# Moving nine dense bursts of a gather-paced kernel to other cycles

## What was changed

In a middle group, no burst begins in cycles 14, 15, 18 and 19 any more, and none as a second burst in cycle 20: nine bursts fewer in cycles 14 to 20. Cycles 23 and 41 get a second burst. Cycles 36 to 39 and 52 to 54 get a "third" burst, which runs whole at the end of the cycle: on TensorE `cross` and `gather_up` one behind the other, ahead of the second burst's `cross` and of the next scores; on VectorE gate and addition one behind the other at the end of the cycle. The number of bursts stays 64. The plans of the first and the last group stay as they were.

```diff
--- before.py
+++ after.py
@@ -63,6 +63,7 @@
 DENSE_SOFT = {20: 0, 36: 1}
 PREP = {21: 0, 37: 1}
 FIRST_SCATTER = 22
+THIRDS = (36, 37, 38, 39, 52, 53, 54)
 LAST_SCATTER = FIRST_SCATTER + len(DENSE) * SETS // 2
 
 
@@ -90,7 +91,7 @@
                 place += 1
 
 
-        self.first, self.second = {}, {}
+        self.first, self.second, self.third = {}, {}, {}
         if not last:
             for c in range(FIRST_SCATTER, LAST_SCATTER):
                 self.first[c] = ("sets", 2 * (c - FIRST_SCATTER))
@@ -100,8 +101,11 @@
             i = 0
             for c in range(self.cycles - 1):
                 busy = c in self.first
-                if not busy and i < BURSTS:
+                if not busy and i < BURSTS and c not in DENSE_LISTS:
                     self.first[c] = ("burst", i)
+                    i += 1
+                if c in THIRDS and not last and i < BURSTS:
+                    self.third[c] = ("burst", i)
                     i += 1
                 if c not in self.second and i < BURSTS and self.may_second(c, busy):
                     self.second[c] = ("burst", i)
@@ -118,7 +122,8 @@
         self.held, holder = {}, None
         for c in range(self.cycles):
             kind, i = self.first.get(c, (None, 0))
-            for piece in ((kind, i), (kind, i + 1) if kind == "sets" else (None, 0), self.second.get(c, (None, 0))):
+            for piece in ((kind, i), (kind, i + 1) if kind == "sets" else (None, 0), self.third.get(c, (None, 0)),
+                          self.second.get(c, (None, 0))):
                 if piece[0] in ("burst", "sets", "turn"):
                     self.held[piece] = holder
                     holder = (piece[0], piece[1] + 1)
@@ -126,7 +131,9 @@
     def may_second(self, c, busy):
         if self.last:
             return c not in self.front and c < self.cycles - 4
-        return c % 2 == 0 or c < FIRST_SCATTER or c in (39, 51, 53)
+        if c < FIRST_SCATTER:
+            return c not in DENSE_LISTS and c < 18
+        return c % 2 == 0 or c in (23, 39, 41, 51, 53)
 
 
 class Count:
@@ -414,6 +421,8 @@
                             load_next(q, i)
                         if kind == "sets" and i % 4 == 2:
                             store_set(q, i // 4)
+                    if c in plan.third:
+                        load_next(q, plan.third[c][1])
                     if c and c % CHUNKS == 0:
                         store(q, plan, c // CHUNKS - 1)
                 store(q, plan, len(plan.tiles) - 1)
@@ -794,6 +803,9 @@
                 dense_done(q, plan, c)
                 if st in MLP_AT:
                     project(m, MLP_AT[st])
+                if c in plan.third:
+                    cross(q, plan, plan.third[c][1])
+                    gather_up(q, plan.third[c][1])
                 second_begun(q, plan, c)
                 next_scores(q, plan, c + 1)
 
@@ -1017,6 +1029,8 @@
                 if st == ATTN_AT:
                     copy_num(m)
                 dense_done(q, plan, c)
+                if c in plan.third:
+                    gelu_burst(q, plan.third[c][1])
                 second_begun(q, plan, c)
 
             def cycles(q, plan):
@@ -1500,6 +1514,9 @@
                     add_mlp(m, MLP_AT[st])
                 if not plan.last and c in DENSE_COPY:
                     keep_dense(q, plan, DENSE_COPY[c])
+                if c in plan.third:
+                    gate_burst(q, plan.third[c][1])
+                    add_burst(q, plan.third[c][1])
                 if c in plan.extra:
                     _, _, g, ch, place = plan.lists[c]
                     pairs(q, place + CHUNKS, best, expert[:, g % 2, :], ch)
```

## The computation

```python
qh = (q_tok @ Wq.T + bq).reshape(-1, 8, 2, 64)
sub_scores = jnp.einsum('nhcf,hcef->nhce', qh, keys)          # 8 heads, 2 halves, 128 keys
s, idx = jax.lax.top_k(sub_scores, 8)
all_scores = (s[:, :, 0, :, None] + s[:, :, 1, None, :]).reshape(-1, 8, 64)
all_idx = (idx[:, :, 0, :, None] * 128 + idx[:, :, 1, None, :]).reshape(-1, 8, 64)
best_s, best_pos = jax.lax.top_k(all_scores, 8)
indices = jnp.take_along_axis(all_idx, best_pos, axis=-1)     # 64 of 16384 experts per token
x = jnp.einsum('nd,nhkd->nhk', q_tok, w_down_embed[indices])
vals = jax.nn.gelu(x) * jax.nn.softmax(best_s, axis=-1)
out = jnp.einsum('nhk,nhkd->nd', vals, w_up_embed[indices])
```

## Baseline

| | |
|---|---|
| time, median of 3 | 9878.04 us (9876.87 to 9879.82) |
| profiled execution, its own time | 9866.41 us |
| span in the profile | 9864.7 us |
| TensorE matmul busy | 7934.2 us, 80% |
| VectorE busy | 7566.4 us, 77% |
| GpSimd busy | 7137.6 us, 72% |
| ScalarE busy | 4991.6 us, 51% |
| mean granted TensorE clock | 0.866 |

### One profiled run, no edit

One profiled execution on the slowest core, in us unless ns is written; L12 is line 12 of the kernel. 1 busy time (PEld: TensorE's weight loads), 2 busy tenths in 40 slices (PEclk: granted clock), 3 DMA queues, 4 the chain that ended last, 5 costly groups with the idle time before them and its releaser, 6 DMA issues.

```text
span 9864.7 us, 145574 instructions
## 1 busy us (share of the span) xinstructions
PE 7934.2 (80%) x31102; PEld 5703.4 (58%) x31102; DVE 7566.4 (77%) x40087; ACT 4991.6 (51%) x9601; POOL 7137.6 (72%) x7318
## 2 busy tenths in 40 slices
PE   8788868888788788887888878888779888778752
PEld 6556546656566565664666655666556665456530
DVE  3678877888777887788877888778877788777775
ACT  3445445555455455554555545555445555445431
POOL 0777777677776777777776767777777677777777
PEclk7889879889888898888998988998889898888875
DMA  1334445545554445544555444554455544554543
GB/s 31 106 106 130 134 137 152 138 131 148 151 149 136 133 143 156 144 134 135 146 156 139 137 138 143 155 144 137 138 147 154 135 140 140 144 137 132 139 136 100
DMA packets 982822, 1338.76 MB, mean 136 GB/s; under 512 B 598929, under 2 KB 730386, under 8 KB 967186
## 3 DMA queue, kind: packets, MB, share of 16 engines
q0 software_dynamic: 350208, 956.77, 34.6%
q1 hardware_dynamic: 631698, 372.24, 13.5%
HBM read 1202.62 MB, written 125.83 MB: 135 GB/s over the span
## 4 chain that ended last, share of the span: by engine, by line
PE 30%; POOL 25%; DVE 17%; issue 11%; ACT 4%; DMA 1%; DVEq 0%; POOLq 0%; ACTq 0%; SPq 0%
POOL ring L471 25%; PE bank_a L543 4%; DVE ring L1362 4%; PE bank_c L543 3%; PE bank_u L664 3%; PE bank_c L575 2%; PE bank_s L630 2%; PE bank_d L703 2%; PE bank_d L685 2%; PE bank_a L584 2%; PE bank_d L693 2%; PE bank_b L584 2%; PE bank_a L575 1%; PE bank_b L555 1%; DVE acc L1390 1%
## 5 line engine op out<-in xcount | busy, mean ns | idle before, releaser
L471 POOL DMA_INDIRECT ring<-in_experts,expert x7296 | 7135.1, 978 | 2710.6 <-issue 2395.8
L1362 DVE CUSTOM_DVE_ANT_0 ring<-ring,tok 128x128 f32<-128x128 f32 x7296 | 1615.7, 287 | 365.0 <-DMA ring<-in_experts,expert 344.7
L664 PE MATMUL bank_u<-ring,ident 128*128 128x512 f32 x1824 | 1103.9, 697 | 201.7 <-ACT ring L930 141.7
L930 ACT ACTIVATE ring<-ring,val 128x128 f32<-128x128 f32 x3648 | 1147.6, 390 | 88.6 <-DVE val L1381 88.6
L920 ACT ACTIVATE tanh<-tanh_in 128x16 f32<-128x16 f32 x456 | 98.3, 216 | 2115.2 <-DVE tanh_in L1370 2115.2
L1390 DVE SCALAR_TENSOR_TENSOR acc<-ring,val,acc 128x128 f32<-128x128 f32 x3192 | 904.0, 346 | 18.5 <-DVE val L1381 5.5
L543 PE MATMUL bank_a<-h,dw 128*128 128x256 f32 x3584 | 887.4, 401 | 0.0
L685 PE MATMUL bank_d<-dense_q,down 128*128 128x256 f32 x1792 | 592.6, 462 | 334.0 <-DVE dense_acc L1319 248.4
L703 PE MATMUL bank_d<-hot_a,hot_b 128*128 128x256 f32 x1792 | 600.9, 468 | 313.8 <-DVE hot_b L1295 244.6
L543 PE MATMUL bank_c<-h,dw 128*128 128x256 f32 x3584 | 816.0, 379 | 0.0
L543 PEld LDWEIGHTS bank_a<-h,dw 128*128 128x128 f32 x3584 | 691.6, 199 | 158.5 <-issue 65.7
(11 more groups left out here) (205 smaller groups left out, 14891.5 us busy)
## 6 DMA issues: line engine op xcount, KB each, us to landing
ring<-in_experts,expert POOLq DMA_INDIRECT x7296
masks_d<-staged SPq DMA_DIRECT2D x112, 1024.0 KB, 4.7
mask<-masks_d SPq DMA_DIRECT2D x224, 512.0 KB
down<-in_down_t SPq DMA_DIRECT2D x448, 128.0 KB
up<-in_up_b SPq DMA_DIRECT2D x448, 128.0 KB
out<-outt SPq DMA_DIRECT2D x114, 64.0 KB
xin<-in_x SPq DMA_DIRECT2D x32, 200.0 KB
w<-in_w SPq DMA_DIRECT2D x2, 1536.0 KB
```

The lines of the kernel that those rows point to most:

```text
L471: pool.indirect_dma_start(ring[:, slot % RING, k, :], None, t["experts"], bass.IndirectOffsetOnAxis(ap=expert[:, g % 2, col:col + 1], axis=0),
L664: mm(bank_u[:, :].rearrange("p (k d) -> p k d", d=DIM), ident[:, :], ring[:, slot % RING, ON_DVE:TOPK, DIM:2 * DIM], start=(head == 0), st ...
L930: last = activate(up_row, up_row, ACT.Copy, scale=val[:, pair % 2, col:col + 1])
L1362: s = step(v.tensor_tensor_reduce(ring[:, r, k, 0:DIM], ring[:, r, k, 0:DIM], tok[:, g % 2, 0:DIM], 1.0, 0.0, ALU.mult, ALU.add, d[:, col: ...
```

## Forecast, written ahead of the run

The prediction took GpSimd's gathers to bound the six middle groups; -24 + 3 + 12 + 2 = -7 us per group, times six about -42 us, gave 9836 us, range 9765 to 9925.

## On the chip

The kernel now needs 0.88% more time.

The changed kernel takes 9963.44 us (median of 4, 9957.45 to 9972.59), the kernel before 9877.46 us (median of 4, 9873.29 to 9879.82): ratio 1.0088, 95% interval 1.0071 to 1.0106. It is 86 us slower; 42 us faster were forecast, and the time lies above the range.

A forecast was written before the change was run, and what follows sets the result against it.

The forecast's parts named there:

- What sets the pace: Six middle groups: gathers set the pace, 896 needing about 1125 of 1197.3 us, leaving some 70 us of GpSimd standing still.
- What the nine bursts give back: Cycles 14, 15 and 18 to 20 of a middle group: moving nine bursts out removes 24 us of standstill.
- The price of 3.2 us a burst: VectorE's cost per burst: 0.69 + 0.41 us of work and 2.1 us waiting for TensorE; nine are 29 us.
- What a third burst costs VectorE: Seven bursts run whole at the ends of cycles 36 to 39 and 52 to 54: 4 us of VectorE each.
- the way to the other side: Third bursts hold VectorE 6 us or more, costing more than cycles 14 to 20 give back; slower had chance 0.25.
- How much of it is lost: Cycles 36 to 39: VectorE already busy 19.9 of 21.4 us, so about 12 of 16 us are lost.
- Cycles 52 to 55: Third bursts in cycles 52 to 54: VectorE's 8.1 us wait for gathered rows hides most of 12 us; 2 charged.
- The two added second bursts: Second bursts at cycles 23 and 41: about 3 us lost at 23, where the ring is full, nothing at 41.
- First and last group unchanged: Outside the six middle groups: the first and last group stay unchanged, adding nothing to the forecast.

## Review

### Why the prediction was wrong

The prediction forecast 42 us less and the kernel became 86 us slower (9963.4 against 9877.5 us, ratio 1.0088). The main cause: seven bursts a group that run whole at the end of a cycle. VectorE runs in program order, and such a burst makes it wait twice: once for TensorE's first product and ScalarE's gelu, once for TensorE's second product. In cycles 36 to 39 of each middle group four of them lengthen a stretch of 66.9 us to 86.6 us; in these cycles the two waits are 15.0 us and the gates and additions themselves 4.4 us. With only those four bursts put back into cycles 14, 15, 18 and 19 the stretch fell to 67.4 us, and the loss from 0.88% to 0.42%; with all seven put back it was 0.01% (interval -0.09% to +0.11%), although the other added bursts, at the ends of cycles 23 and 41, stayed. The second cause is that the nine bursts taken out of cycles 14 to 20 gave back 13.2 us of a group and not 24.

By steps:

- **What sets the pace.** The prediction took the gathers to be the limit of a whole middle group, because 896 of them at 0.95 + 0.31 us make about 1125 of 1197 us, and read the rest, 70 us, as standstill to be won back. That step failed. It holds for a part of the group only: in cycles 40 to 55 of the group looked at, 59% of the chain that ended last were gathers and 19% issue, but from cycle 14 to cycle 39, where all nine bursts were taken out and four put in, there was no gather in it. There TensorE, ScalarE and VectorE, waiting for each other, set the length of the cycles, and GpSimd stands still when the ring is full because they are late. The slack was small too: VectorE waited for gathered rows only 10.8 us of a group before (mean of the six), and 0.9 us after. And the standstill was not 70 us but 44, as a gather took 0.98 us on average; it fell from 18 to 14 us in cycles 14 to 21 and rose from 44 to 59 us over the group (idle time of GpSimd beyond 0.305 us a gather, mean of the six).
- **What the nine bursts give back.** Forecast 24 us of a group, measured 13.2 (201.1 to 187.8 us in cycles 14 to 21). The price of 3.2 us a burst was VectorE's work (1.1) and its wait (2.1), added up. The work went: VectorE was busy 8.8 us less. The waits hardly did: its idle time there fell by 4.5 us, from 45.2 to 40.7, where nine times 2.1 had been counted as 19. VectorE's waits for TensorE's second product fell from 17.3 to 6.6 us, but its wait for the tower's standard deviation rose from 10.1 to 17.6 us. This is the largest miss of the sum, 10.8 us a group. One group shows it, cycles 14 to 21, before and then after:

```profile
DVE dense_acc L1319 <- PE bank_d L693: 17.3, 7, 4.3
DVE rstd L1111 <- ACT std L875: 10.1, 9, 1.8
```

```profile
DVE rstd L1125 <- ACT std L887: 17.8, 9, 5.8
...
DVE dense_acc L1333 <- PE bank_d L702: 6.5, 4, 2.5
```

  So the wait for a burst had run alongside the tower's own chain (convolution, square, variance, root), which ends last more often now; this is read from the waits, and no run shortened that chain to test it. Which bursts mattered can be read from two runs: the four first bursts of cycles 14, 15, 18 and 19 cost 9.5 us (197.3 against 187.8 us), and the second bursts of cycles 14, 15 and 20 put back beside them cost nothing there (197.0 us). VectorE stands 2.94 us in front of the gate of one third burst, and the next cycle's dot products, which do not need it, run behind it without a wait for rows. The Trainium skill says on its page "PSUM — Partial Sum Buffer", section "Engine vs sequencer instructions", that the queues of ScalarE and VectorE are strictly first in, first out; the trace agrees, by these 2.94 us.
- **What a third burst costs VectorE.** Forecast 4 us each. In cycles 36 to 39 it is 4.9 us (19.7 / 4). In the trace VectorE was held 6.3 us by the one of cycle 38, whose two products took 2.07 us each at a granted clock of 0.50, and waited only 1.46 us for the one of cycle 39, whose products took 1.13 us at 0.97. So a part of the price goes with the clock that TensorE has there, which the forecast did not take in. The prediction had named as the way to the other side that a third burst holds VectorE 6 us or more and that the third bursts then cost more than cycles 14 to 20 give back. The second half came true (19.7 + 6.2 against 13.2 us), the first did not on average.
- **How much of it is lost.** Forecast 12 of 16 us in cycles 36 to 39, because VectorE was busy 19.9 of 21.4 us there. The row was read rightly, but only three quarters were charged, and nothing was hidden: all of 19.7 us was lost, 7.7 more than forecast. These four cycles took 14.8 to 19.8 us, and in them the consumers had caught up with the gathers; after the change they take 18.7 to 24.5.
- **Cycles 52 to 55.** Forecast 2 us lost, since VectorE waited 8.1 us for rows there. The wait did go (7.6 us per group to none), but the thirds brought 11 us of other waits and 3 us of work; 6.2 us were lost, 4.2 more than forecast.
- **The two added second bursts.** Forecast 3 us at cycle 23 and nothing at 41. Cycles 22 to 25 took 5.5 us more, but some of that was there as bursts in cycles 18 and 19 before: with the thirds taken out and these two second bursts kept, the group took 1197.1 us against 1196.7. That exchange is neutral. In cycles 40 to 42, 4.0 us were added; without third bursts it was 1.4.
- **First and last group unchanged.** Wrong for the last one. Its plan changes too, but that is worth nothing: the kernel before with this part of the change alone had the ratio 0.9998 (0.9988 to 1.0007). It still became 17.5 us shorter, since the loop now ends with its consumers behind and the rows of the next tile gathered (with the same last group and no third bursts it took 1288.9 us, against 1287.9 before and 1270.4 after); VectorE's 18.9 us of waiting for rows in its first twelve cycles are gone. That one-time return hides a sixth of the 107 us which the six groups lost.

The sum with measured terms, per middle group: -13.2 + 5.5 - 1.3 + 19.7 + 4.0 - 3.2 + 6.2 = +17.8 us (from unrounded means), six times +107, and -17.5 for the last group. The remaining 6 us lie ahead of the loop, where nothing differs between the plans; the five other kernels had 1394 to 1397 us there and this one 1402.5, and why is not known.

How much of the loss is the waiting in program order was tested by moving work: with all bursts left where the change puts them, but VectorE's gate and addition of six of the seven thirds placed behind the next cycle's dot products, the ratio fell from 1.0088 to 1.0050, VectorE's waits at gates and additions from 28.1 to 7.7 us per group, and the group by 10.9 us. Of these, 8.1 us came back in cycles 52 to 55, which became shorter than before the change: there the cause is shown. In cycles 36 to 42 only 1.8 us came back of 23.7, as a wait of 8.6 us for ScalarE's exponentials in cycle 40 took the place of the others. So it is shown that the third bursts in cycles 36 to 39 cost the time, but how much of it another order could save is open. Three things remain in that run: VectorE's added work in full cycles (4.4 us), TensorE's order, in which a third burst's products stand ahead of the next work, and TensorE's low clock there.

### What to carry to other kernels

When engines that feed each other run in program order, price a piece of work by what stands between its steps on the engine that runs full: at the end of a cycle, with nothing in between, 1.1 us of VectorE's work made the stretch 4.9 us longer on average. That an engine's own minimum is near the total does not make it the limit of every stretch; look, stretch by stretch, at which engines the chain that ended last runs through, and at who waits for the engine's product and how long. And what a removed wait gives is bounded by the next chain that ends just behind it: here the price of nine bursts, added up, was 29 us, and 13.2 came back.

### What the runs showed of the hardware that was not expected

- The granted TensorE clock is lower after than before in cycles 36 to 39 (0.69 against 0.75 of full speed in the group shown), though TensorE is busier there (50.0 against 37.0 us). A product of four matmuls took 2.07 us where 0.50 was granted and 1.13 us where 0.97 was. Ahead of the slow third burst of cycle 38 TensorE had stood 7.14 us for VectorE's part of a set and then had run one product of 2.08 us at 0.50; ahead of the fast one of cycle 39 it had stood at most 2.6 us since 4685 us. For the same 31102 matmuls it is busy 8000.8 us after and 7934.2 before, and the `cross` products make most of it (499 against 462 ns a matmul). The clock alone does not order the kernels: with only the third bursts of cycles 52 to 54 the profiled execution had a mean clock of 0.859 and TensorE busy 7998.6 us, much as the changed kernel (0.860, 8000.8 us), and the loss was half.
- ScalarE's table load of 1.28 us for the gelu did not lengthen the third burst of cycle 38: it began at 4678.96 us, right behind the set's copy, and the gelu began at 4681.10 us, 0.04 us after TensorE's product ended at 4681.06 us. The Trainium skill gives the same 1283 ns on its page "ScalarE: Activation LUTs", section "What ACT_TABLE_LOAD costs", together with a drain of about 1380 ns; the trace does not show a standstill of that length on either side of this load. ScalarE stood 0.02 us between the copy and the load and 0.86 us between the load and the gelu, spent waiting for the product: 2.16 us in all from copy to gelu. Over the whole profiled execution the quickest pair of ScalarE's instructions with a table load between them lay 1.31 us apart, end to start.
- One chip's kernel before took 9877.5 us and the other's 9856.5 us, 0.2% apart, as much as some effects looked for here. Ratios on one chip were needed for them, and even so 1.0042 (1.0026 to 1.0059) and 1.0050 (1.0033 to 1.0067) are not told apart.
